# Moving one maximum over gathered rows from layer 2's first place to the end of layer 1's sums

## The chip, the core and the metric

The kernel runs on one NeuronCore of a Trainium2 chip. Its engines are TensorE (PE, matmuls; PEld is its weight load), VectorE (DVE), ScalarE (ACT), GpSimd (POOL, which here issues the gathers) and SyncE (SP, which issues the other DMAs). Each engine works through its own instructions in order; semaphores tie them together. The metric is the device time of one execution in microseconds, the median of several.

## The reference, cut to what matters

Eight images (graphs) of 1024 nodes with 128 features each pass through four layers. Before each layer the features are normalized and clipped at zero, after it its result is added to `x`.

```python
# layer 0: for each node the maximum over its first S = 25 neighbours
vals, idx = jax.lax.top_k(scores, 25)              # the 25 neighbours of lowest index
feats = jax.vmap(lambda x, i: x[i])(X, idx)
agg = feats.max(axis=2)                            # maximum over gathered rows
out = relu(concat([X, agg]) @ W + b)
# layers 1, 2 (4 heads) and 3: graph attention
e = where(adj > 0, leaky_relu(s1[:, None] + s2[None, :]), NEG_BIG)
h_prime = softmax(e) @ (h @ W)                     # layer 1: followed by elu
```

Layer 0 depends on the input alone in its first part: `h` of layer 0 comes from `x`, so the lists of neighbours and the gathers of an image can be made long before its turn.

## The kernel before, in words

**Images and turns.** An image has T = 8 tiles of 128 nodes. After a prologue the kernel runs eight turns, b = 0 to 7. Turn b finishes layer 0 of image b and computes its layers 1 to 3. In turns 0 to 6 (`more`) the preparation of image b + 1 is woven between, and in turns 0 to 5 (`more2`) the first part of that of image b + 2. Turns 0 to 5 are one hardware loop, 6 and 7 are written out.

**Gathers.** For each tile GpSimd issues 23 indirect DMAs (L438), one for each of the first 23 neighbours, each of 128 rows of 512 bytes, into one of three slots of `gathered`. Tile t of image b takes slot t % 3. `gather` waits for the list of indices of its tile (`index_ready`, from `list_sets`) and for `gather_free`, which counts finished maxima: the gathers of tile t wait until the maximum of tile t - 3 has been taken. For t = 0 that is the maximum over tile 6 of the image before (t = 1: over its tile 7). The order on GpSimd is that of images and tiles.

**The maximum.** `take_maximum(b, t)` runs on VectorE: it waits for the tile's gathers (`gather_done`), takes two halving maxima (L560, 128x1408 and 128x768 elements) and a reduction (L564) into `agg`. Its last instruction raises `gather_free`. Tiles 0 to 3 go through `agg` first, then TensorE turns them (`turn_agg`), then tiles 4 to 7 follow.

**Order by hand.** Where in a turn the work for the next images is done stands in tables that are keyed (layer, i): i = -1 is before a layer's attention, i = 0, 1, ... the places of its row-tile sums (8 in layers 1 and 3, 16 in layer 2, as it has two groups of two heads). On VectorE `beside(b, layer, i, more2)` looks at these tables at each place: `NEAR`, `LISTS` (the index lists, L525 to L537), `UNIT_MAXIMA`, `ONE_HOTS` and `MAXIMA`. `MAXIMA` gives the tile of image b + 1 whose maximum is taken there. Tile 7 has no entry: its maximum is taken at the start of the next turn.

**Layer 1's end.** TensorE sums tile i (L1389), ScalarE scales the halves (L1087), and VectorE does a pair of tiles at each odd i: at `i = 7`, after `beside`, it waits for `acc_used`, adds the halves (L785), divides, takes the elu with ScalarE's help (L1093, L827) and the statistics (L459). At i = 6 it does the norm of tiles 0 to 3 (`HALF_NORMS`, L488 to L481) and the list of tile 4 (`LISTS[1, 6]`). After the last pair come the norm of tiles 4 to 7, ScalarE's `h` (L966), TensorE's transposes (L1227), ScalarE's `hT` (L1015), and layer 2's products (L1335). In TensorE's order the one-hot sums `unit(b + 1, 0)` (L1214) stand ahead of the transposes of tiles 4 to 7.

**Layer 2's start.** VectorE masks the edges of head 0 (L680, L682) and head 1 (eight L680 in a row), then comes place i = 0. From there on ScalarE makes the edges of heads 2 and 3 (L1025) between the scalings, and VectorE masks them (L680).

Of the kernel before, what the change touches and what calls it, by code (L numbers as in the profile page):

```python
# [44 lines left out]
def graph_layers(nc, x, adj, w0, b0, w1, a1, w2, b2, a2, w3, a3, out):  # L45
# [54 lines left out]
    NEAR = {(1, 4): (4, 5), (2, 9): (6, 7), (3, 5): (8, 9)}  # L100
    CODES = {(1, 5): 4, (2, 10): 6, (3, 6): 8}
    LISTS = {(1, 0): 3, (1, 6): 4, (2, -1): 5, (2, 11): 6, (3, -1): 7, (3, 6): 8}
    MAXIMA = {(1, 2): 0, (2, 0): 1, (2, 3): 2, (2, 7): 3, (2, 14): 4, (3, 1): 5, (3, 7): 6}
    ONE_HOTS = {(1, 5): 0, (2, -1): 1, (2, 10): 2, (2, 12): 3}
    UNIT_MAXIMA = {(2, -1): 0, (3, 0): 3}
    HALF_NORMS = ((1, 6), (2, 13))
# [21 lines left out]
    with ExitStack() as ctx:  # L128
# [326 lines left out]
        def _(dve):  # L455
# [91 lines left out]
            def take_maximum(b, t):  # L547

                of_slot = len(range(t % SLOTS, T, SLOTS))
                if t >= T // 2:  # L550

                    dve.wait_ge(agg_ps, 2 * b + 1)
                elif not (isinstance(b, int) and b == 0):
                    dve.wait_ge(agg_ps, 2 * b)
                dve.wait_ge(gather_done[t % SLOTS], b * (16 * FIRST * of_slot) + 16 * FIRST * (t // SLOTS + 1))
                rows = gathered[:, t % SLOTS, :].rearrange("p (k c) -> p k c", k=FIRST)
                left = FIRST
                for _ in range(2):
                    pairs = left // 2
                    step(nc.vector.tensor_tensor(rows[:, 0:pairs, :], rows[:, 0:pairs, :], rows[:, left - pairs:left, :],  # L560
                                                 ALU.max))
                    step.settle()
                    left -= pairs
                nc.vector.tensor_reduce(agg[:, t % (T // 2), :], rows[:, 0:left, :].rearrange("p k c -> p c k"),  # L564
                                        AX.X, ALU.max).then_inc(gather_free, 1)
# [23 lines left out]
            def pick(b, u):  # L589

                half, k = u // NP, FIRST + u % NP
                dve.wait_ge(rank_kept, 2 * (b * T + 4 * half + 4))
                if u % NP >= 2:
                    dve.wait_ge(unit_ps, b * NU + u - 1)
                nc.vector.tensor_scalar(one_hots[half][:, u % 2, :, :], ranks[:, half, :, :], RANKED - k, None,  # L595
                                        ALU.is_equal).then_inc(one_hot_ready, 1)
# [40 lines left out]
            def beside(b, layer, i, more2):  # L637
# [10 lines left out]
                if (layer, i) in ONE_HOTS:  # L648
                    pick(b + 1, ONE_HOTS[layer, i])
                if (layer, i) in MAXIMA:  # L650
                    take_maximum(b + 1, MAXIMA[layer, i])

# [862 lines left out]
```

## Time and profile before

| | us |
|---|---|
| median of 3 runs | 2311.01 (2307.21 to 2311.41) |
| the profiled execution | 2302.79 |
| its span, first to last instruction | 2301.1 |
| GpSimd busy | 1584.8 (69%) |
| VectorE busy | 1588.8 (69%) |
| TensorE busy | 1498.1 (65%) |
| ScalarE busy | 1053.9 (46%) |
| mean granted TensorE clock | 0.786 of full speed |

Busy time is the sum of an engine's instructions. GpSimd's pause of 0.30 us after each gather is issue time, in which it waits for nothing that the profile shows; so GpSimd can be occupied without a gap at 75% busy. A time in the trace counts from the span's start.

### The profile page before, as it was taken

Reading aid. Unit: us, or ns where it says so; the run is one execution under the profiler, and the core shown is the slowest. Engines: PE = TensorE matmul, PEld = TensorE weight load, DVE = VectorE, ACT = ScalarE, POOL = GpSimd, SP = SyncE. Lnnn points to the kernel's source line nnn. Section 1 sums busy time; section 2 is a strip of 40 time slices with the busy share of each in tenths; the row PEclk is TensorE's granted clock in tenths of the full one; section 3 lists DMA queues with packets and bytes.
Section 4 is the critical chain, followed back from the end, with each engine's and each line's share of the span. In section 5 each row is a group of like instructions: output and inputs, shape, how many; then the busy total and the mean of one; then the engine's idle time right before and its main releaser. Section 6 shows DMA issues by size and latency. Waiting matters only on the chain.

```text
span 2301.1 us, 50800 instructions
## 1 busy us (share of the span) xinstructions
PE 1498.1 (65%) x19639; PEld 1195.9 (52%) x19669; DVE 1588.8 (69%) x4005; ACT 1053.9 (46%) x2129; POOL 1584.8 (69%) x1486
## 2 busy tenths in 40 slices
PE   1314566875768766875768766875768766873676
PEld 1212344764646644764646644754546644762565
DVE  5345468766787668766787668766787668764664
ACT  2321245544475245543475245543474345533463
POOL 3777777777787777777777777777777777772000
PEclk8556768977788768987789778987788778976787
DMA  5665342244322433234323442134312432231000
GB/s 179 188 203 158 78 95 68 45 78 86 87 49 60 89 95 68 42 79 89 86 48 61 88 96 67 42 79 90 86 47 60 86 94 51 44 63 24 1 3 10
DMA packets 104990, 175.96 MB, mean 76 GB/s; under 512 B 27283, under 2 KB 68885, under 8 KB 102677
## 3 DMA queue, kind: packets, MB, share of 16 engines
q0 software_dynamic: 47104, 96.56, 22.5%
q1 hardware_dynamic: 57620, 75.84, 10.0%
q8 instruction: 169, 2.77, 0.5%
q14 instruction: 97, 0.79, 0.1%
HBM read 147.13 MB, written 25.17 MB: 75 GB/s over the span
## 4 chain that ended last, share of the span: by engine, by line
PE 35%; DVE 31%; issue 13%; ACT 12%; POOL 5%; DMA 3%; SPq 1%; DVEq 0%; ACTq 0%; POOLq 0%
PE ps_acc L1389 10%; ACT edges L1025 5%; POOL gathered L438 5%; PE ps_s L1189 4%; DVE edges L668 3%; PE ps_acc L1335 3%; PE ps_acc L1397 3%; PE ps_x L1299 3%; DVE part L744 2%; DVE edges L680 2%; PE ps_s L1214 2%; DMA adj_in<-in_adj_dram 2%; PE ps_acc L1402 2%; ACT cols L1087 2%; DVE top L531 2%
## 5 line engine op out<-in xcount | busy, mean ns | idle before, releaser
L438 POOL DMA_INDIRECT gathered<-h_table,index x1472 | 1582.3, 1075 | 504.2 <-issue 446.2
L1389 PE MATMUL ps_acc<-part,edges 128*128 128x129 bf16 x6144 | 447.8, 237 | 188.9 <-DVE edges L671 188.9
L1389 PEld LDWEIGHTS ps_acc<-part,edges 128*128 128x128 bf16 x6144 | 406.7, 106 | 222.5 <-DVE edges L671 179.7
L1397 PE MATMUL ps_acc<-part,edges 128*128 128x66 bf16 x6144 | 311.7, 198 | 124.5 <-DVE edges L680 115.1
L1087 ACT ACTIVATE cols<-ps_acc,t_neg 128x33 f32<-128x33 f32 (+1 forms) x384 | 126.9, 337 | 560.4 <-PE ps_acc L1389 385.9
L1397 PEld LDWEIGHTS ps_acc<-part,edges 128*128 128x128 bf16 x6144 | 273.9, 101 | 143.8 <-DVE edges L680 85.4
L1402 PE MATMUL ps_acc<-npart,mask 128*128 128x66 bf16 x3072 | 274.1, 201 | 0.0
L1025 ACT ACTIVATE edges<-ps_x,s_steep 128x1024 bf16<-128x1024 f32 x224 | 235.8, 1118 | 54.5 <-PE ps_x L1299 40.7
L560 DVE TENSOR_TENSOR gathered<-gathered 128x1408 f32<-128x1408 f32 (+1 forms) x128 | 164.8, 1288 | 28.3 <-DMA gathered<-h_table,index 26.1
L966 ACT ACTIVATE h<-xc,shift,rstd 128x128 f32<-128x128 f32 x192 | 79.0, 483 | 225.6 <-DVE shift L481 225.1
L1402 PEld LDWEIGHTS ps_acc<-npart,mask 128*128 128x128 bf16 x3072 | 171.0, 101 | 0.0
L680 DVE TENSOR_TENSOR edges<-edges,mask 128x1024 bf16<-128x1024 bf16 x224 | 143.4, 687 | 32.3 <-ACT edges L1025 26.5
L1214 PE MATMUL ps_s<-edges,h_part 128*128 128x512 bf16 x553 | 141.0, 417 | 16.4 <-DVE edges L595 12.2
L1189 PE MATMUL ps_s<-near,minus_one 128*128 128x256 bf16 x700 | 116.5, 302 | 47.1 <-ACT ranks L998 47.1
L785 DVE TENSOR_TENSOR cols<-cols 128x258 f32<-128x258 f32 (+1 forms) x128 | 46.1, 360 | 144.0 <-ACT cols L1087 121.9
L1025 ACT ACTIVATE edges<-ps_s,s_steep 128x1024 bf16<-128x1024 f32 x128 | 137.7, 1208 | 0.0
L1227 PE MATMUL ps_x<-ident,h 128*128 128x128 f32 x256 | 66.7, 335 | 104.5 <-ACT h L966 101.3
L1087 ACT ACTIVATE cols<-ps_acc,t_pos 128x33 f32<-128x33 f32 (+1 forms) x384 | 126.5, 336 | 0.0
L983 ACT ACTIVATE near<-ps_mask 128x1024 bf16<-128x1024 bf16 x64 | 66.0, 1031 | 120.0 <-PE ps_mask L1177 114.0
L1189 PEld LDWEIGHTS ps_s<-near,minus_one 128*128 128x128 bf16 x700 | 74.0, 108 | 62.9 <-issue 49.1
L1214 PEld LDWEIGHTS ps_s<-edges,h_part 128*128 128x128 bf16 x576 | 59.2, 106 | 90.2 <-issue 38.1
L1227 PEld LDWEIGHTS ps_x<-ident,h 128*128 128x128 f32 x256 | 35.5, 151 | 132.5 <-ACT h L966 92.4
(155 smaller groups left out, 2582.5 us busy)
## 6 DMA issues: line engine op xcount, KB each, us to landing
adj_in<-in_adj_dram SPq DMA_DIRECT2D x64, 512.0 KB
gathered<-h_table,index POOLq DMA_INDIRECT x1472
h_table<-edges SPq DMA_DIRECT2D x16, 1024.0 KB, 6.4
edges<-in_x_dram SPq DMA_DIRECT2D x8, 512.0 KB, 7.7
h_plain<-edges SPq DMA_DIRECT2D x32, 128.0 KB, 7.2
x_next<-h_plain SPq DMA_DIRECT2D x8, 512.0 KB, 4.1
h<-h_plain SPq DMA_DIRECT2D x8, 512.0 KB, 4.3
x_next<-in_x_dram SPq DMA_DIRECT2D x8, 512.0 KB
```

Of the source, the lines that this page charges most:

```text
L438: nc.gpsimd.indirect_dma_start(out=gathered[:, t % SLOTS, k * C:(k + 1) * C], out_offset=None, in_=rows, in_offset=bass.IndirectOffsetOnAx ...
L560: step(nc.vector.tensor_tensor(rows[:, 0:pairs, :], rows[:, 0:pairs, :], rows[:, left - pairs:left, :], ALU.max))
L680: ins = nc.vector.tensor_tensor(edges[:, g, t, :], edges[:, g, t, :], mask[:, t, :], ALU.min)
L966: nc.scalar.activation(dst[:, t, :], src[:, t, :], ACT.Relu, bias=shift[:, k, t:t + 1], scale=rstd[:, k, t:t + 1]).then_inc(h_ready, 1)
L1025: nc.scalar.activation(edges[:, g, t, :], s1_row(k).rearrange("p a n -> p (a n)"), ACT.Relu, bias=s2_steep[:, at:at + 1], scale=STEEP).the ...
L1087: ins = nc.scalar.activation(halves[:, i % 4, s, g * D1:(g + 1) * D1], acc[:, g, s, :], ACT.Copy, scale=e[:, at:at + 1])
L1189: ins = nc.tensor.matmul(dst[:, r % 2, j % 2 * 2 * P:(j % 2 + 1) * 2 * P].rearrange("p (t n) -> p t n", t=2), minus_one[:, 0:1].to_broadca ...
L1214: ins = nc.tensor.matmul(unit_out[u], h0_part[:, k, j, :], one_hots[half][:, u % 2, j, :], start=(j == k == 0), stop=(j == T - 1 and k == 2))
L1227: ins = nc.tensor.transpose(ps_x[:, half, t % 4 * P:(t % 4 + 1) * P], src[:, t, :], ident[:, :])
L1389: ins = nc.tensor.matmul(acc[:, side * D1:(side + 1) * D1], edges[:, 2 * side, j, t * P:(t + 1) * P], part[:, k, at:at + D1], start=(j == ...
L1397: nc.tensor.matmul(acc[:, g * 2 * D1:(g + 1) * 2 * D1], edges[:, g0 + g, j, t * P:(t + 1) * P], part[:, k, at:at + 2 * D1], start=(j == g ...
L1402: ins = nc.tensor.matmul(acc_v[:, :, 1, :], mask[:, j, t * P:(t + 1) * P], npart[:, k, at:at + HG * D1].rearrange("p (h d) -> p h d", h=HG ...
```

## The change

The maximum over tile 1 of the next image leaves the key (2, 0) and takes the key (1, 7). Nothing else differs; the table has seven entries as before, and the order of tiles is the same.

```diff
-    MAXIMA = {(1, 2): 0, (2, 0): 1, (2, 3): 2, (2, 7): 3, (2, 14): 4, (3, 1): 5, (3, 7): 6}
+    MAXIMA = {(1, 2): 0, (1, 7): 1, (2, 3): 2, (2, 7): 3, (2, 14): 4, (3, 1): 5, (3, 7): 6}
```

On VectorE the three instructions (two L560, one L564) now stand between the list of tile 4 (place i = 6) and the wait for `acc_used` of the last pair of layer 1 (place i = 7). They are issued in turns 0 to 6, for images 1 to 7.

## Rows read from the trace of the kernel before

**Rows 1.** Waits of GpSimd: who waited for whom, us in total, times, longest.
```profile
POOL gathered L438 <- issue: 446.2, 1464, 0.3
...
POOL gathered L438 <- DVE agg L564: 24.8, 6, 7.0
```

**Rows 2.** One turn's stretch: us, PE, PEld, DVE, ACT, POOL busy, granted clock, DMA.
```profile
1060.10:1319.20 259.10, 183.56 (x2453) 147.75 (x2457) 191.67 (x478) 128.33 (x258) 196.51 (x184) 0.82 0.34 73
```

**Rows 3.** Timeline of VectorE, layer 1's end, turn 4: start, us, operation, idle before.
```profile
1398.80 0.24 DVE L537 TENSOR_SCALAR index<-top,first_row 128x24 uint32<-128x24 f32 x1
1398.97 0.43 DVE L785 TENSOR_TENSOR cols<-cols 128x258 f32<-128x258 f32 x1
...
1411.65 1.33 DVE L691 TENSOR_TENSOR wh<-wh,b_all 128x1120 f32<-128x1120 f32 x1 [0.48 <-ACT wh L1046]
```

**Rows 4.** Timeline of VectorE, the same place in turn 6.
```profile
1914.40 0.42 DVE L785 TENSOR_TENSOR cols<-cols 128x258 f32<-128x258 f32 x1
```

**Rows 5.** Timeline of ScalarE, layer 1's end, turn 4.
```profile
1395.10 0.36 ACT L1087 ACTIVATE cols<-ps_acc,t_pos 128x129 f32<-128x129 f32 x1
...
1405.89 1.65 ACT L966 ACTIVATE h<-xc,shift,rstd 128x128 f32<-128x128 f32 x4 [3.56 <-DVE shift L481]
```

**Rows 6.** Timeline of TensorE, from layer 1's end into layer 2, turn 4.
```profile
1400.07 7.36 PE L1214 MATMUL ps_s<-edges,h_part 128*128 128x512 bf16 x23 [0.51 <-issue]
...
1407.87 0.74 PE L1335 MATMUL ps_acc<-wr,hT 128*128 128x140 f32 x4
1408.79 2.51 PE L1335 MATMUL ps_acc<-wr,hT 128*128 128x140 f32 x12 [0.18 <-ACT wh L1046]
1411.13 1.88 PE L1299 MATMUL ps_x<-hT,wr 128*128 128x512 f32 x4
```

**Rows 7.** Timeline of VectorE, layer 2's first places, turn 4.
```profile
1439.14 2.60 DVE L560 TENSOR_TENSOR gathered<-gathered 128x1408 f32<-128x1408 f32 x2
...
1443.22 1.28 DVE L680 TENSOR_TENSOR edges<-edges,mask 128x1024 bf16<-128x1024 bf16 x2
...
1449.65 0.69 DVE L680 TENSOR_TENSOR edges<-edges,mask 128x1024 bf16<-128x1024 bf16 x1 [2.32 <-ACT edges L1025]
```

**Rows 8.** Chain of work that ended last, layer 2's first places, turn 4.
```profile
1439.27 0.35 PE ps_acc L1397 x6
...
1460.50 3.02 ACT edges L1025 x3
```

**Rows 9.** Timeline of GpSimd: gathers of turns 1 and 2, 4, 5, and the last one.
```profile
536.40 0.94 POOL L438 DMA_INDIRECT gathered<-h_table,index  x1 [0.30 <-issue]
...
656.40 7.19 POOL L438 DMA_INDIRECT gathered<-h_table,index  x1 [0.30 <-issue]
...
795.82 0.95 POOL L438 DMA_INDIRECT gathered<-h_table,index  x1 [0.30 <-issue]
...
1444.05 1.27 POOL L438 DMA_INDIRECT gathered<-h_table,index  x1 [7.02 <-DVE agg L564]
...
1833.48 0.94 POOL L438 DMA_INDIRECT gathered<-h_table,index  x1 [0.30 <-issue]
...
2089.47 0.95 POOL L438 DMA_INDIRECT gathered<-h_table,index  x1 [0.30 <-issue]
```

**Rows 10.** Timeline of VectorE: tile 6's maximum in turn 5, tile 7's in turn 7.
```profile
1823.13 1.50 DVE L564 TENSOR_REDUCE agg<-gathered 128x128 f32<-128x768 f32 x1
...
2093.35 2.62 DVE L560 TENSOR_TENSOR gathered<-gathered 128x1408 f32<-128x1408 f32 x2 [10.95 <-DMA gathered<-h_table,index]
```

**Rows 11.** Timeline of TensorE, from layer 2 into layer 3, turn 4.
```profile
1502.33 1.59 PE L1227 MATMUL ps_x<-ident,h 128*128 128x128 f32 x4 [4.12 <-ACT h L966]
1503.71 4.33 PE L1335 MATMUL ps_acc<-wr,hT 128*128 128x131 f32 x16
```

**Rows 12.** Busy time by stretch, columns as in rows 2.
```profile
1407.00:1408.00 1.00, 1.00 (x7) 0.67 (x6) 0.93 (x4) 0.58 (x3) 0.83 (x1) 1.00 0.93 57
...
1505.00:1506.00 1.00, 1.00 (x4) 0.77 (x4) 0.24 (x1) 0.50 (x2) 0.70 (x2) 0.50 0.65 151
```

## The prediction

> **What bounds the kernel now.** I read the page first, then the waits, then the chain of waits, then the timelines of the places that the change touches. On the page no engine is busy for more than 69% of the span, so the bound must change from stretch to stretch. The waits show that GpSimd is occupied nearly throughout all the same: beside its gathers it has 446.2 us of issue pauses between them, and only 24.8 us of waiting for a maximum, in six turns, 7.0 us at most [rows 1]. Those waits are all of one kind: the gathers of tile 4 wait for the maximum over tile 1, which has just been taken at layer 2's first place, as in turn 4 at 1444.05 [rows 9]. It is tempting to read from this that GpSimd bounds the kernel and that an earlier maximum takes 24.8 us off. But an engine that waits 7 us in a turn is not that turn's bound: the attention work on PE, DVE and ACT (I call it the compute chain) takes 259 us a turn [rows 2], in which GpSimd with its 184 gathers (196.5 us busy and 184 pauses of 0.30 us) fills 252, and is made to wait. The other direction, DVE waiting for gathers on the path, is on the path once behind the prologue: at the start of turn 7, where DVE stands 10.95 us until the gathers of tile 7 have landed at 2093.35 [rows 10]. So the compute chain sets the turns 0 to 5, and in turn 6, which has less to prepare, GpSimd is late by 10.95 us. Turn 7 has no gathers and follows from its start.
>
> **What is added.** Three DVE instructions at place (1, 7). Their length at the old place is 1443.22 - 1439.14 = 4.08 us from start to next start [rows 7]. Is DVE waiting there? No: the list of tile 4 ends at 1399.04, and the add of the last pair starts at 1398.97, in the pipeline right behind it with no idle time, although ScalarE's halves for it were done at 1395.46 [rows 3, 5]. DVE is late there by 3.5 us already, and the same add follows its list without idle time in all seven turns; the last stands at 1914.40 [rows 4]. So nothing covers the 4.08 us on DVE. What follows is one string: last pair, elu, statistics, norm, `h` from 1405.89 to 1407.54 with ScalarE idle for 3.56 us before it, as it waited for the norm [rows 5], the transposes, `hT`, and layer 2's products of these tiles [rows 6]. One piece could cover part: TensorE does the one-hot sums from 1400.07 to 1407.4 and turns tiles 4 to 7 only behind them [rows 6]. But `h` of the last tile is ready at 1407.54, when that cover has just ended, and 4.08 us more of DVE finds TensorE idle. The maximum's own data are there: tile 4's first gather at 1444.05 stood 7.02 us behind the last of tile 3 [rows 9], and 23 gathers take at least 23 x 1.25 = 28.7 us, so tile 1's were issued by 1379.6, 19 us before the new place. Its semaphores add no wait. Behind it in DVE's queue stand also the list of tile 5 and one one-hot mask; they run between the norm and 1411.65, where DVE itself waited only 0.48 us [rows 3], and they move with `hT`. Cost: 4.08 us a turn, seven times.
>
> **What is removed.** The same 4.08 us at place (2, 0). Does that come back? The chain of waits leaves DVE there: from head 1's masks it goes over to TensorE's sums at 1439.27, and then runs over ScalarE's edges up to 1463.5 [rows 8]. DVE does its maximum beside that, catches up, and stands idle for 2.32 us at 1449.65 waiting for ScalarE [rows 7]. Taking the maximum away makes this idle time longer. The return is between 0 (the chain never touches it) and 4.08 - 2.32 = 1.76 us, which is what DVE could still be behind if part of its later order mattered. I take 0, since the chain's rows speak directly.
>
> **What the clock does.** TensorE ends its one-hot sums at 1407.4 and will now stand until the first `h`, at about 1410.4: 3 us idle, where today it has none. The nearest row is the start of layer 3: a wait of 4.12 us, transposes, then sixteen products in 4.33 us, with the granted clock down to 0.50, the lower level of 1.2 GHz [rows 11, 12]. At layer 2's start the clock is 1.00 (2.4 GHz), and the sixteen take 1411.30 - 1407.87 = 3.43 us [rows 6, 12]. So the extra cost lies between 0 and 0.9 us for these, or 1.8 us if the 1.88 us of L1299 slowed by half as well. Below nothing is possible only by a lucky shift of a slow stretch elsewhere; I see no reason for one that is the same in all turns. My idle time is shorter than the row's, so I take 0.4 us. The turn then gains 4.08 + 0.4 = 4.5 us.
>
> The Trainium skill ("TensorE: Matmul & The Clock Gate", section "HAM oscillation — how this bites in real kernels") warns that gaps between groups of matmuls put the clock back to its lower level, so that the next group runs slow. The trace agrees in layer 3, with 0.50 behind the wait of 4.12 us [rows 11, 12]. By this rule the clock falls in every turn here too; that is the rival with 1.8 us below.
>
> **GpSimd.** The wait of tile 4's gathers goes. What is late next? The gathers of tile 0 need the maximum over tile 6 of the image before. In turn 5 that ends at 1824.63 [rows 10], and the first gather of image 7 starts at 1833.48 [rows 9], so GpSimd can come forward by 8.6 us against the compute chain before this edge holds it. It will get there, since a turn now takes 264 us and an image's 184 gathers without a wait 795.82 - 536.40 = 259.4 us [rows 9]. This last number also says how little the removed wait is worth: in turns 2 to 4, where GpSimd waits up to 7 us in the middle of DVE's masks, it needs that much less afterwards, as a gather that runs beside those masks is stretched: the one at 656.40 took 7.19 us where most take 0.94 [rows 9].
>
> **The sum, at the start of turn 7.** The compute chain was ready 10.95 us before 2093.35, at 2082.4; it comes to 2082.4 + 7 x 4.5 = 2113.9. GpSimd: 1824.63 + 0.3 + 6 x 4.5 = 1851.9 for the first gather of image 7, then 259.4 less one pitch of 1.25 us to the start of its last, then 2093.35 - 2089.47 = 3.9 us until it has landed [rows 9, 10]: 2113.9 too. Before, this point was 2093.35. So + 20.6 us, that is 31.5 us of added work of which the 10.95 us of waiting at the end swallow a third. The span goes from 2301.1 to 2321.7, the profiled execution from 2302.8 to 2323.4. The median of the runs is 8.2 us above the profiled one, so I forecast 2331 us, and take changes within 0.2% (4.6 us) as not told from no change.
>
> **The rivals.** (a) The clock falls each turn: 4.08 + 1.8 = 5.9 us; 2082.4 + 7 x 5.9 = 2123.7, + 30 us, 2341 us. For it: the layer 3 row. Against: a shorter idle time, and the slow stretch ends within microseconds. (b) Part comes back in layer 2: 1.76 us a turn, so 2.3 us net. Compute 2098.5, GpSimd 1824.9 + 13.8 + 262.1 = 2100.8, + 7.5 us, 2318 to 2319 us. For it: the masks of heads 2 and 3 still come from DVE's queue. Against: its idle time right behind the old place. (c) Faster: the maximum is covered by TensorE's one-hot sums, at (1, 7), and GpSimd's head start decides turn 7's start. Then compute stays at 2082.4 and the gathers land at 1824.9 + 262.1 = 2087.0, 6.4 us earlier: 2304.6 us; at 259.4 us an image from image 1 on GpSimd may not catch up at all, and it is about - 1 us, 2310. It decides only if the one-hot sums end after 1411.4, four microseconds later than they do. (d) Net cost under 1.5 us a turn: the 10.95 us swallow all, no change. Nothing speaks for it beyond (b) and (c) being partly true together.
>
> **How the numbers follow.** Forecast 0.70, (a) 0.11, (b) 0.09, (c) 0.05, (d) 0.05. Its own range is 2326 to 2336; with the ends of (a) and (b) 2317 to 2341. Faster 0.05; within 0.2%, (d) and what of (b) and (c) falls there, 0.07; slower 0.88.
>
> **What would show it.** In the timeline of DVE, L560 and L564 between L537 and the last L785 of layer 1, that L785 at 4.1 us after the list; on TensorE an idle time of about 3 us ahead of L1227 behind the one-hot sums, and the clock in the microseconds after it. In the waits, no or little POOL waiting for L564 at tile 4 but some at tile 0, 4 us a turn. The wait of 10.95 us in turn 7 shrinks to about nothing. At layer 2's first places DVE's idle time of 2.32 us grows by about 4. The forecast is wrong if L785 after the list comes no later against ScalarE's halves, if L1227 of tiles 4 to 7 starts right behind the one-hot sums in most turns, or if layer 2 gets shorter by more than 1 us.

## The result, and the profile after

| | before | after |
|---|---|---|
| median of 4 runs each, same chip | 2309.11 us (2306.74 to 2311.41) | 2334.70 us (2331.69 to 2336.32) |
| profiled execution | 2302.79 us | 2336.32 us |
| its span | 2301.1 us | 2334.6 us |

The ratio is 1.0112 with a 95% interval of 1.0098 to 1.0126: slower by 25.6 us. The forecast was + 20.6 us and 2331 us. The profiled execution of before is 3.9 us below the lowest of its four runs here and that of after is the highest of its four, so the two spans differ by 33.5 us, more than the medians. Sizes below are read from the profiles, the verdict from the medians.

VectorE's timeline of after at layer 1's end, turn 4, answers to [rows 3] (start, us, operation, idle before):

```profile
1424.45 0.24 DVE L537 TENSOR_SCALAR index<-top,first_row 128x24 uint32<-128x24 f32 x1
1424.60 2.61 DVE L560 TENSOR_TENSOR gathered<-gathered 128x1408 f32<-128x1408 f32 x2
1427.24 1.46 DVE L564 TENSOR_REDUCE agg<-gathered 128x128 f32<-128x768 f32 x1
1428.62 0.43 DVE L785 TENSOR_TENSOR cols<-cols 128x258 f32<-128x258 f32 x1
...
1442.81 1.32 DVE L691 TENSOR_TENSOR wh<-wh,b_all 128x1120 f32<-128x1120 f32 x1 [1.89 <-ACT wh L1046]
```

The add of the last pair (L785) comes 4.17 us behind the list, where it came 0.17 us behind it. From that add to L691 it was 12.7 us and is 14.2 us now. TensorE's timeline of the same stretch shows why; it answers to [rows 6]:

```profile
1425.53 7.52 PE L1214 MATMUL ps_s<-edges,h_part 128*128 128x512 bf16 x23 [0.32 <-issue]
1436.19 1.63 PE L1227 MATMUL ps_x<-ident,h 128*128 128x128 f32 x4 [3.15 <-ACT h L966]
1437.61 4.84 PE L1335 MATMUL ps_acc<-wr,hT 128*128 128x140 f32 x16
1442.25 2.76 PE L1299 MATMUL ps_x<-hT,wr 128*128 128x512 f32 x4
```

TensorE stands idle for 3.15 us behind the one-hot sums, as forecast (3 us). Then the sixteen products take 4.84 us instead of 3.43, and the first spread (the four L1299 that write `ps_x`) 2.76 us instead of 1.88 [rows 6]. Busy time by stretch shows which of the two clock levels that is (us, PE, PEld, DVE, ACT, POOL busy, granted clock, DMA share, GB/s):

```profile
1434.00:1435.00 1.00, 0.00 (x0) 0.00 (x0) 0.83 (x6) 0.00 (x0) 0.69 (x2) 1.00 0.26 66
1440.00:1441.00 1.00, 1.00 (x5) 0.91 (x4) 0.92 (x1) 0.48 (x2) 1.00 (x1) 0.50 0.22 66
...
1445.00:1446.00 1.00, 1.00 (x4) 0.41 (x3) 0.00 (x0) 0.90 (x1) 0.75 (x1) 1.00 0.23 57
```

The clock is still at 1.00 in the idle time, is at 0.50 (1.2 GHz) while the products run, and is back at 1.00 at 1445. Not every turn pays the same. In turn 1 nearly the same idle time, 3.11 us, is followed by products of 4.21 us and a first spread at full pace:

```profile
642.41 4.21 PE L1335 MATMUL ps_acc<-wr,hT 128*128 128x140 f32 x16
```

At the old place, layer 2's first, VectorE now waits longer (compare [rows 7]):

```profile
1466.33 4.89 DVE L680 TENSOR_TENSOR edges<-edges,mask 128x1024 bf16<-128x1024 bf16 x8
1474.71 0.69 DVE L680 TENSOR_TENSOR edges<-edges,mask 128x1024 bf16<-128x1024 bf16 x1 [3.49 <-ACT edges L1025]
...
1481.66 0.69 DVE L680 TENSOR_TENSOR edges<-edges,mask 128x1024 bf16<-128x1024 bf16 x1 [2.32 <-ACT edges L1025]
...
1483.28 2.61 DVE L560 TENSOR_TENSOR gathered<-gathered 128x1408 f32<-128x1408 f32 x2
```

It stands idle for 3.49 us for ScalarE's edges where the maximum was, and the idle time of 2.32 us further on is there as before. From head 1's masks to the next maximum it takes 16.95 us (1466.33 to 1483.28), and took 16.98 us in before (1434.28 to 1451.26). The 4.08 us removed have become idle time. GpSimd's waits of after, in total, times and the longest (compare [rows 1]), and three of its gathers:

```profile
POOL gathered L438 <- DVE agg L564: 56.5, 7, 11.7
```

```profile
1454.58 0.94 POOL L438 DMA_INDIRECT gathered<-h_table,index  x1 [0.30 <-issue]
...
1862.36 0.94 POOL L438 DMA_INDIRECT gathered<-h_table,index  x1 [11.67 <-DVE agg L564]
...
2116.51 0.94 POOL L438 DMA_INDIRECT gathered<-h_table,index  x1 [0.30 <-issue]
```

GpSimd waits more, not less. It waits no longer at tile 4 (turn 4's at 1454.58 follows without a wait). It waits five times at tile 0, for the maximum over tile 6 of the image before, 7.31 to 11.67 us each, and twice at tile 5, for the maximum over tile 2, 6.1 us together. And at the start of turn 7 VectorE finds the gathers landed; the 10.95 us of [rows 10] are gone:

```profile
2125.29 2.62 DVE L560 TENSOR_TENSOR gathered<-gathered 128x1408 f32<-128x1408 f32 x2
```

To see where the time went I cut each turn at VectorE's instructions in the timelines and summed over turns 0 to 6. A turn starts at its first L845. "Last pair" is from layer 1's L694 to the last L785 of layer 1; "products" from there to layer 2's L700; "sums" from there to layer 3's L694. "Rest" is what is left of the turn, ahead of and behind these. Turn 7 is taken up to VectorE's last row in the timeline, two L808.

| us | last pair | products | sums | rest | turns 0 to 6 | turn 0 starts at | turn 7 |
|---|---|---|---|---|---|---|---|
| before | 395.7 | 111.5 | 655.1 | 649.1 | 1811.4 | 266.2 | 220.1 |
| before, second profile | 395.0 | 111.5 | 655.5 | 649.6 | 1811.6 | 267.5 | 220.1 |
| after | 424.8 | 125.7 | 652.9 | 649.5 | 1852.9 | 267.9 | 210.4 |
| filled idle time | 425.5 | 112.0 | 658.8 | 649.9 | 1846.3 | 271.6 | 210.5 |
| extra 4 us | 425.3 | 121.6 | 650.4 | 653.0 | 1850.2 | 268.9 | 220.7 |
| extra 1.5 us | 408.2 | 112.4 | 653.6 | 655.3 | 1829.4 | 270.8 | 220.7 |
| at (1, 3) | 404.2 | 111.5 | 658.7 | 648.6 | 1823.0 | 266.5 | 210.5 |
| held gathers | 425.1 | 127.1 | 649.5 | 651.3 | 1852.9 | 270.7 | 223.2 |
| at (2, -1) | 396.0 | 126.5 | 651.1 | 655.7 | 1829.2 | 265.8 | 210.4 |
| at (1, 3) but for image 1 | 403.2 | 111.5 | 654.2 | 646.5 | 1815.4 | 268.3 | 214.0 |

Before to after: + 29.1 us (7 x 4.16) for the maximum, + 14.3 us (7 x 2.0) for the slow products, - 2.2 us in the sums, + 0.4 in the rest, - 9.7 in turn 7, and + 1.7 in the prologue, together 33.6 us, the difference of the spans to a tenth.

The small figure for the rest hides two larger ones. At the start of turns 1 to 5, where the hardware loop starts its next turn, VectorE stands idle and waits for nothing that the profile shows. These are turn 5's in before and in after:

```profile
1575.79 0.69 DVE L845 SCALAR_TENSOR_TENSOR xc<-ps_s,x_next 128x512 f32<-128x512 f32 x1 [5.69 <-issue]
```

```profile
1605.10 0.69 DVE L845 SCALAR_TENSOR_TENSOR xc<-ps_s,x_next 128x512 f32<-128x512 f32 x1 [3.10 <-issue]
```

Over the five turns that is 21.8 us in before (3.08 to 5.69 each) and 16.0 us in after (3.06 to 3.66), 5.8 us less. The remainder of the rest has therefore grown by 6.2 us, for which no run here shows a cause.

### The profile page after: what moved, and what is told of

Read it like the earlier page. It is cut to its first block, busy times and chain, and to the rows that moved or that the text cites. A ratio compares the mean times of both kernels' runs of the same rounds, so it can differ in the third digit from the quotient of the medians.

```text
span 2334.6 us, 50800 instructions
## 1 busy us (share of the span) xinstructions
PE 1524.8 (65%) x19639; PEld 1211.9 (52%) x19669; DVE 1590.9 (68%) x4005; ACT 1056.9 (45%) x2129; POOL 1578.9 (68%) x1486
## 4 chain that ended last, share of the span: by engine, by line
PE 32%; DVE 28%; POOL 14%; issue 14%; ACT 10%; DMA 1%; DVEq 0%; ACTq 0%; SPq 0%; POOLq 0%
POOL gathered L438 14%; PE ps_acc L1389 11%; ACT edges L1025 5%; PE ps_acc L1335 4%; PE ps_s L1189 4%; DVE edges L668 3%; PE ps_acc L1397 3%; PE ps_x L1299 3%; DVE part L744 2%; DVE gathered L560 2%; ACT cols L1087 2%; PE ps_acc L1402 2%; PE ps_x L1227 2%; DVE edges L680 2%; DVE stats L459 1%
## 5 line engine op out<-in xcount | busy, mean ns | idle before, releaser
L560 DVE TENSOR_TENSOR gathered<-gathered 128x1408 f32<-128x1408 f32 (+1 forms) x128 | 164.8, 1287 | 16.4 <-DMA gathered<-h_table,index 14.2
L1227 PE MATMUL ps_x<-ident,h 128*128 128x128 f32 x256 | 74.7, 361 | 128.7 <-ACT h L966 125.3
L785 DVE TENSOR_TENSOR cols<-cols 128x258 f32<-128x258 f32 (+1 forms) x128 | 46.0, 360 | 139.6 <-ACT cols L1087 130.1
L1335 PE MATMUL ps_acc<-wr,hT 128*128 128x131 f32 (+1 forms) x384 | 113.0, 458 | 4.7 <-ACT wh L1046 4.5
```

Of the source, the lines that this page charges most:

```text
L1227: ins = nc.tensor.transpose(ps_x[:, half, t % 4 * P:(t % 4 + 1) * P], src[:, t, :], ident[:, :])
L1335: nc.tensor.matmul(o, hT[:, t * P:(t + 1) * P], wr[layer][:, :], start=True, stop=True)\
```

## The experiments

All times are medians with the kernel before run on the same chip, and every ratio is against it: 2308.44 us beside the first four, 2309.70 us beside the others.

**Filling the idle time (from the changed kernel).** Behind the one-hot sums TensorE repeats a product 48 times into a bank that it is about to overwrite.

```diff
                             unit(b + 1, NP - 2)
+                            pe.wait_ge(turned_sb, b * 8 + 4)
+                            for _ in range(48):
+                                nc.tensor.matmul(ps_x[:, 1, 0:P], ident_bf[:, :], ident_bf[:, :], start=True, stop=True)
```

> The changed kernel (2334.7 us, 1.0112 of before) with 48 matmuls of 128x128 added on TensorE right behind the one-hot sums of layer 2's start, where the trace of the changed kernel shows TensorE idle for 3.15 us ahead of the transposes of tiles 4 to 7; their result is used by nobody. Theory A (of the 5.7 us that a turn's way from layer 1 to layer 2 grew, 4.1 are the moved maximum and 1.6 the granted clock, which the idle time brings to 0.50): the clock stays at 1.00 through layer 2's sixteen products, these take 3.4 us instead of 4.84, and 7 x 1.6 = 11 us come back: about 2323 us, ratio 1.006. Theory B (the clock is no cause; the rest is VectorE's order or the waits on ScalarE): the time stays at 1.011, or gets worse by up to 7 x 0.5 us.

Measured: 2331.47 us, ratio 1.0100 (1.0084 to 1.0117). TensorE's timeline and a stretch of this kernel in turn 4:

```profile
1433.69 2.84 PE L1317 MATMUL ps_x<-ident_bf 128*128 128x128 bf16 x48
1437.21 1.48 PE L1227 MATMUL ps_x<-ident,h 128*128 128x128 f32 x4 [0.68 <-ACT h L966]
1438.55 0.74 PE L1338 MATMUL ps_acc<-wr,hT 128*128 128x140 f32 x4
1439.56 2.51 PE L1338 MATMUL ps_acc<-wr,hT 128*128 128x140 f32 x12 [0.27 <-ACT wh L1046]
```

```profile
1440.00:1441.00 1.00, 0.86 (x7) 0.63 (x5) 1.00 (x3) 0.54 (x3) 0.71 (x1) 1.00 0.23 66
```

Locally theory A holds in full: the clock stays at 1.00, the sixteen products take 3.5 us again, and the products' column falls from 125.7 to 112.0, where it was 111.5 in before. So the slow products are the clock's, and the clock's fall is the idle time's. But of these 13.7 us only 6.6 stay over the turns (1852.9 to 1846.3), since the sums take 5.9 us longer. In the medians it is 3.2 us, and the intervals overlap. The 11 us expected did not come. The next experiment but one shows what the clock does in the sums.

**The addition without the removal (from the kernel before).** The maximum stays at (2, 0); VectorE gets two reductions at layer 1's last place.

```diff
+                if (layer, i) == (1, 7):
+                    for _ in range(2):
+                        step.settle()
+                        step(nc.vector.tensor_reduce(cols[:, 7 * C:8 * C], xc[:, 0:8, :].rearrange("p k c -> p c k"),
+                                                     AX.X, ALU.max))
```

> The kernel before, with the maximum of tile 1 left at layer 2's first place, and two reductions of 128x1024 added on VectorE at layer 1's last place (result unused), about 4 us there. It has the addition of the change without its removal. Theory A (the removal at layer 2's first place returns nothing and the earlier release of GpSimd is worth nothing): as slow as the changed kernel, ratio 1.011 (about 2335 us), within 3 us of it. Theory B (the removal gives back up to 1.8 us a turn): slower than the changed kernel by up to 12 us, ratio up to 1.016.

Measured: 2344.70 us, ratio 1.0166 (1.0147 to 1.0184), 10 us slower than the changed kernel. Theory B allows that figure, but its reason is wrong: turns 0 to 6 take 1850.2 us, 2.7 us less than in the changed kernel, so the removal returned nothing there. What this kernel takes longer is in turn 7 (220.7 against 210.4, 10.3 us), where it still waits for its gathers. Neither theory had this right, as theory A had the early release worth nothing.

**Another place (from the kernel before).**

```diff
-    MAXIMA = {(1, 2): 0, (2, 0): 1, ...
+    MAXIMA = {(1, 2): 0, (1, 3): 1, ...
```

> The maximum over tile 1 at place (1, 3) instead of (2, 0) or (1, 7). There VectorE's timeline of before shows 3.65 us of idle time behind the maximum of tile 0, so that 4.1 us of work cost about 0.5 us a turn. Theory A (the place costs, not the move; GpSimd's earlier release is worth nearly nothing since the compute chain sets the turns): 7 x 0.5 = 3.5 us, mostly swallowed by the 10.95 us in which turn 7 waits for gathers: ratio 0.998 to 1.001. Theory B (the earlier release of the gathers of tile 4 takes up to 24.8 us out of GpSimd's queue and GpSimd decides): 0.990 to 0.993. If the move itself costs wherever it goes: above 1.005.

Measured: 2302.58 us, ratio 0.9976 (0.9965 to 0.9988): faster than before by 5.9 us, a small gain, but clear of its interval. VectorE's timeline of turns 0 and 7 of this kernel:

```profile
348.47 1.62 DVE L560 TENSOR_TENSOR gathered<-gathered 128x1408 f32<-128x1408 f32 x1 [5.57 <-DMA gathered<-h_table,index]
...
2094.44 2.62 DVE L560 TENSOR_TENSOR gathered<-gathered 128x1408 f32<-128x1408 f32 x2 [0.42 <-DMA gathered<-h_table,index]
```

So the move is no cost in itself; its place is. Turn 7's start gains (0.42 us of waiting instead of 10.95), and turn 0 pays, as image 1's gathers are not there yet. These two do not add up to the 5.9 us: by the table turns 0 to 6 are 11.6 us longer than in before, 8.3 of them in turn 0, and turn 7 is 9.6 us shorter, so the profiled span is 2.3 us longer and not shorter. The gain stands in the medians alone, as both profiles of before lie at the low end of its runs and this kernel's is 3.0 us above its median. Where it arises no trace here shows. This kernel also shows the clock's part in the sums. Two stretches of it, each 24 us behind layer 2's L700, in turn 1 and turn 4:

```profile
669.63:671.63 2.00, 2.00 (x20) 1.35 (x19) 0.43 (x1) 0.80 (x4) 1.60 (x2) 0.50 0.25 66
1450.87:1452.87 2.00, 1.80 (x21) 1.11 (x19) 0.43 (x1) 0.82 (x4) 1.60 (x2) 1.00 0.25 66
```

It is the same program at the same point: TensorE began layer 2's first sums 20.15 us behind L700 in both turns, after 13.45 us of waiting. In turn 4 the clock has come back, in turn 1 not yet. From L700 to the first L785 of layer 2 it takes 30.9 us in turn 1 and 29.9 in turn 4. In the filled kernel turns 1 to 6 all have the longer form (30.7 to 30.9 us), in the changed one turns 0 to 6 take 29.8 to 30.5. The same stretch of turn 4, 24 us behind L700, has the clock at 1.00 in before and at 0.50 in the filled kernel:

```profile
1438.87:1440.87 2.00, 1.85 (x21) 1.07 (x18) 1.97 (x3) 0.82 (x4) 0.00 (x0) 1.00 0.20 16
```

```profile
1469.67:1471.67 2.00, 2.00 (x20) 1.35 (x18) 0.40 (x1) 0.82 (x4) 1.57 (x2) 0.50 0.30 74
```

A stretch at the lower level that was taken away at one place thus came partly back at the next.

**A smaller addition (from the kernel before).** As above, with one reduction of 128x768.

> The kernel before with one reduction of 128x768 (about 1.5 us, result unused) added on VectorE at layer 1's last place, nothing moved. Theory A (the compute chain grows by the added time in every turn, and the 10.95 us of waiting for gathers at turn 7's start swallow as much): 7 x 1.5 = 10.3 us added, all swallowed: ratio 0.999 to 1.001, with the wait at turn 7's start near 0 to 1 us. Theory B (nothing is swallowed, the wait moves along): ratio 1.0045. If 1.5 us of idle TensorE is already enough for the lower clock, add up to 7 x 1.5 us: 1.004 to 1.005 under A as well, which the granted clock in the microseconds after it would show.

Measured: 2328.38 us, ratio 1.0089 (1.0073 to 1.0105), 20 us slower. Next to nothing is swallowed, so theory A failed; the 20 us are also twice what theory B expected. In turn 7 of this kernel:

```profile
2114.81 2.62 DVE L560 TENSOR_TENSOR gathered<-gathered 128x1408 f32<-128x1408 f32 x2 [9.73 <-DMA gathered<-h_table,index]
```

The wait moves along with turn 6, because tile 4's gathers are still released at (2, 0) of turn 6: from there four tiles of gathers take longer than the compute chain to turn 7, whenever turn 6 begins. In these runs the 10.95 us went only where the release came earlier. The profile of this kernel is 23.3 us longer than that of before. Of these, 12.5 are in the column of the last pair (1.8 a turn), 4.6 in the prologue, and 6.2 in the rest of the turns (655.3 against 649.1). Of the 6.2, 1.4 are idle time at the start of turns 1 to 5; the cause of the others is open. The products took 112.4 us, so a delay of 1.8 us did not bring the lower clock to them.

**(1, 3) but for image 1 (from the kernel before).** VectorE's turn 0 is written out with the old table, the loop runs from 1 with the new one. This also takes away one of the five times that VectorE's loop starts its next turn.

```diff
+                maxima = MAXIMA if isinstance(b, int) and b == 0 else MAXIMA_LATER
...
-            with dve.Fori(0, B - 2) as b:
+            turn(0, True, True)
+            step.restart()
+            with dve.Fori(1, B - 2) as b:
```

> The maximum over tile 1 at place (1, 3) for images 2 to 7, and at (2, 0) as before for image 1; VectorE's turn 0 is written out ahead of its loop for that. With (1, 3) in every turn turn 0 grew from 271.9 to 280.2 us, since VectorE stood 5.57 us there for image 1's gathers, and turn 7's wait for gathers fell from 10.95 to 0.42 us. Theory A (the early release is worth the 10.95 us at turn 7's start, and only turn 0 cannot pay for it): turn 0 is back at 272 us, the other turns stay, about 7 us faster than with (1, 3) everywhere: ratio 0.994 to 0.996. Theory B (GpSimd's chain through all images sets turn 7's start, so that what turn 0 gains is waited for at turn 7): no faster than with (1, 3) everywhere, 0.997 to 0.999.

Measured: 2301.32 us, ratio 0.9962 (0.9949 to 0.9975), the fastest kernel here, 8.4 us under before; its interval overlaps that of (1, 3) everywhere. Turn 0 falls from 280.2 to 268.1 us, more than expected. 2.6 us of that have nothing to do with the maximum: VectorE stands idle for 0.60 us at the start of turn 1, where it stood 3.20 us at (1, 3) everywhere. Turn 1 takes 263.9 us instead of 259.3, with 3.7 us of waiting for gathers in it, and at turn 7 the wait is back in part:

```profile
2092.22 2.62 DVE L561 TENSOR_TENSOR gathered<-gathered 128x1408 f32<-128x1408 f32 x2 [3.69 <-DMA gathered<-h_table,index]
```

So both theories hold a share: some of turn 0's gain is waited for later, in turns 1 and 7, as GpSimd's chain of gathers is then the later one.

**Held gathers (from the changed kernel).** GpSimd waits ahead of tile 4's gathers until VectorE is past layer 2's first place.

```diff
                 pool.wait_ge(gather_free, b * T + t + (t < 2))
+                if b and t == 4:
+                    pool.wait_ge(edges_ready, (b - 1) * (NG * T) + (G0[2] + 2) * T + 2)
```

> The changed kernel (maximum at (1, 7)), but GpSimd holds tile 4's gathers until VectorE has masked the second edge tile of head 2, behind layer 2's first place, which is about where they were released before. Theory A (10 us of the change's cost are paid back by the earlier release, through the wait at turn 7's start): the wait of some 7 to 10 us at turn 7's start is there again, and the kernel takes 2334.7 + 6 to 10 = 2341 to 2345 us, ratio 1.014 to 1.016, like the kernel with the added reductions (1.0166). Theory B (the kernel with the added reductions was slower than the changed one because the removal at (2, 0) returns 1.4 us a turn): no change against the changed kernel, ratio 1.011.

Measured: 2354.77 us, ratio 1.0195 (1.0182 to 1.0208), 20 us above the changed kernel. GpSimd in turn 6 and VectorE in turn 7 of this kernel:

```profile
2008.99 0.94 POOL L440 DMA_INDIRECT gathered<-h_table,index  x1 [8.16 <-DVE edges L682]
...
2139.46 2.62 DVE L562 TENSOR_TENSOR gathered<-gathered 128x1408 f32<-128x1408 f32 x2 [11.02 <-DMA gathered<-h_table,index]
```

Theory A holds in kind: turns 0 to 6 are equal to a tenth (1852.9 us both), turn 7 is 12.8 us longer, and the wait there is back at 11.02 us. The gathers are held somewhat longer than in before: in turn 6 here they start 10.9 us behind the first of head 1's masks (1998.08), in turn 4 of before 9.8 us. So the early release pays back 12.8 us by this kernel and 10.3 us by the one with the added reductions. In the profiles the held and the changed kernel differ by 15.6 us, of which 2.8 are the prologue; the medians differ by 20, more than the 6 to 10 expected, and the last 4 us are open.

**Ahead of layer 2's attention (from the kernel before).**

```diff
-    MAXIMA = {(1, 2): 0, (2, 0): 1, ...
+    MAXIMA = {(1, 2): 0, (2, -1): 1, ...
```

> The maximum over tile 1 ahead of layer 2's attention (place (2, -1)), behind the list of tile 5 and the one-hot mask, where VectorE stood idle 0.48 us for layer 2's products. TensorE does the sixteen products and the spreads of s1 beside it, so no idle time stands ahead of these products. Theory A (the work costs its 4.1 us less the idle time, 3.6 us a turn, and the clock costs only where TensorE stands idle ahead of the products): 7 x 3.6 = 25 us less 10 swallowed at turn 7's start, + 15 us, ratio 1.006 to 1.007, and the products take 3.4 us as in the kernel before. Theory B (the clock has no share in the changed kernel's cost; place alone): the same ratio as the changed kernel, 1.011.

Measured: 2311.32 us, ratio 1.0014 (1.0003 to 1.0026), some 12 us under theory A's lower end. TensorE's timeline of this kernel in turn 4, and one of its stretches:

```profile
1417.91 0.74 PE L1335 MATMUL ps_acc<-wr,hT 128*128 128x140 f32 x4
1418.92 2.51 PE L1335 MATMUL ps_acc<-wr,hT 128*128 128x140 f32 x12 [0.28 <-ACT wh L1046]
...
1422.98 1.88 PE L1299 MATMUL ps_s<-hT,wr 128*128 128x512 f32 x4
1426.86 0.27 PE L1343 MATMUL ps_small<-ident,top_s 128*4 128x128 f32 x1 [2.00 <-DVE top_s L694]
```

```profile
1429.00:1430.00 1.00, 1.00 (x4) 0.39 (x3) 0.59 (x2) 1.00 (x4) 0.89 (x1) 0.50 0.25 66
```

The same three instructions, one place later, lie beside TensorE's two spreads, which VectorE used to wait for: the products' column grows by 2.1 us a turn and not by 3.6. TensorE idles 2.00 us behind the spreads instead of 3.15 ahead of the products; the clock falls as well (0.50 at 1429), but only once the next one-hot sums run, and the timeline shows the products at full pace. In the profile turns 0 to 6 are 17.8 us longer than in before: 15.0 in the products, 6.6 in the rest, of which no run shows the cause, and 4.1 less in the sums. With 9.7 us paid back in turn 7 some 8 us are left, and 1.6 us of the medians. The gap between these two figures is open, as it is for the other kernels.

**The kernel before once more.**

> The kernel before once more, for a second profile: its first one (2302.8 us) is at the low end of its runs (2303.0 to 2314.1). If the runs differ by the granted clock's stretches, turns of about 259 us and some of 1 us more or less are seen, with the low stretch beside layer 2's edge masks 22 or 26 us long; if they differ by the prologue, turn 0 starts later.

Measured: 2304.38 us in its one run. The turns agree with the first profile to 0.8 us each, 1811.6 against 1811.4 us in all, and the prologue is 1.3 us longer. Both profiles lie under the medians of before, 2308.44 and 2309.70 us. What puts other runs of before at up to 2314 us is in neither, so a difference of two profiles is here 3 to 8 us larger than that of the medians.

## Why the prediction came out as it did

**The added work: right.** 4.08 us a turn were forecast at (1, 7) with nothing to cover them; the column of the last pair grew by 4.16 us a turn on the mean, 3.3 to 4.8 in single turns. From layer 1's third pair to its last, L785 to L785, it is 20.5 us in turn 4 instead of 16.5. The rows that said so were the list and the add without idle time between them [rows 3, 4].

**The removed work: right.** 0 was taken, with 1.76 as the bound. In the kernel that keeps the maximum at (2, 0) beside the added work the turns are not longer than in the changed one (1850.2 and 1852.9 us). The idle time of 2.32 us behind the old place [rows 7] was the sign. It did not itself grow by about 4 us, as forecast; a second idle time of 3.49 us came ahead of it.

**The clock: mechanism right, size wrong.** The step "My idle time is shorter than the row's, so I take 0.4 us" failed. 3.15 us of idle time cost as much as the 4.12 us of layer 3's row and more: 4.84 us for the sixteen products and 2.76 for the first spread, 14.3 us over seven turns, 2.0 a turn on the mean (0.9 in turn 1, 2.1 to 2.4 in the others) where I had 0.4 and 1.8 as the upper end. The Trainium skill ("TensorE: Matmul & The Clock Gate", section "HAM oscillation — how this bites in real kernels") says that a gap sets the clock back for the next group of matmuls, and the trace agrees: 0.50 at 1440 behind an idle time of 3.15 us. This was rival (a)'s ground, and it came true: turns 0 to 6 grew by 41.5 us, 5.9 a turn, which is (a)'s figure and not the forecast's 4.5. Filling the idle time did not give its price back, as low stretches trade places: 13.7 us less in the products were 6.6 us less in the turns.

**What is swallowed: right size, wrong worth of the release.** 10.95 us were forecast; turn 7 is 9.7 us shorter than before. This holds only because the move also releases tile 4 earlier. The sum used that, since it let GpSimd run without a wait, and yet the text said that the removed wait is worth little. The held gathers show 12.8 us in turn 7 for it, the added reductions 10.3, and the single reduction shows that with the old release next to nothing is swallowed. Turn 7 was also not the only late arrival in before: VectorE stood 1.94 us for tile 7's gathers at 1837.08, in turn 6, and this wait is gone too.

**GpSimd's pace: wrong.** I took 259.4 us for an image's gathers from turn 1, so 258.2 us from the first to the last start. But image 7's own rows of before give 2089.47 - 1833.48 = 256.0 us [rows 9], and in after it is 2116.51 - 1862.36 = 254.2 us. Of these 4.0 us, 2.2 were in my own rows. Most of the others is a wait of 1.22 us at tile 4 in turn 6, which before still had and after has not. With the 3.9 us until the last has landed GpSimd was done at 2120.4, and VectorE came 4.9 us later, at 2125.29. So the two chains, which I had equal at 2113.9, were not equal; the compute chain decides there.

**The start of the loop's turns: not in the sum.** The forecast had no term for it. VectorE's idle time at the start of turns 1 to 5 fell by 5.8 us and the remainder of the rest grew by 6.2, so that the two nearly cancel.

Together: forecast 7 x 4.5 - 10.95 = 20.6 us; read from the profiles 41.5 - 9.7 + 1.7 = 33.5 us, and 25.6 us in the medians. The time lies in the range given, with a clock term too small by a factor of five. That is in part luck. Profile against profile, the kernel took 33.5 us more where 20.6 were forecast, and the profiled execution 2336.3 us where it was 2323.4. The median came near because I had added 8.2 us from profile to median, and after's median lies 1.6 us below its profile.

## What to carry to other kernels

GpSimd waited in most turns, and that did not bound them; its one large late arrival, at the start of turn 7, did cost time. When you find such an arrival, look which edge releases it, and whether another place gives the same early release. Such a place has idle time in front of the engine's next wait, as (1, 3) here. Or it lies beside something that the engine waits for anyway, as (2, -1), which cost 2.5 us a turn where (1, 7) cost 5.9. It does not lie in a string in which every next operation starts without idle time. Where added work makes TensorE idle, count the slow matmuls behind the gap as part of the price, and don't expect all of it back when the gap is filled: here the lower clock came back at the end of the next gap. And when the profile is at one end of the kernel's runs, compare profile with profile and median with median before you call a forecast right.

## What the runs showed of the hardware

A gather can be held for about as long as VectorE streams `tensor_tensor` with both operands in SBUF. In the changed kernel one that GpSimd started beside the eight masks above (1466.33 to 1471.22) took six times its usual 0.94 us:

```profile
1466.38 5.66 POOL L438 DMA_INDIRECT gathered<-h_table,index  x1 [0.30 <-issue]
```

In the kernel before, where the maximum's two L560 followed the masks directly, the like one took 7.19 us [rows 9], and one beside five masks (1456.48 to 1459.57) took 4.10 us. It depends on the operands: none of the gathers of after that started beside an L682, which takes one operand from PSUM, or beside the reduction L564 took more than 0.95 us. The Trainium skill ("SBUF — State Buffer", section "Who interferes with whom") says that a VectorE instruction with two SBUF inputs contends with a GpSimd instruction that reads SBUF, and infers that the making of descriptors isn't held up by a `tensor_tensor`, since this takes only the read side of the shared pair of ports. Here gathers, whose DMAs are made on GpSimd, were held up beside `tensor_tensor` of bf16 operands in SBUF, so for these the measurement decides against the inference. Which port was the cause no run here tells.

At the start of a hardware loop's next turn VectorE stood idle for 3.0 to 6.3 us in the nine kernels. At the start of turn 6, which is written out, it was 0.15 us. In the kernel whose turn 0 is written out, turn 1 started after 0.60 us.
